# Field-pair products with a tower on one Trainium2 core: one array shape for the diagonals, blocks and tower steps moved in TensorE's row, and a last layer in two halves

### What does this kernel compute?

```
e = stack([tbl_f[ids[:, f]] for f in range(40)], axis=1)     # 512 x 40 x 64
for each pair p = (i < j) of the 40 fields:                  # 780 pairs
    z[:, p] = sum_e (e[:, i] @ W[p])[:, e] * e[:, j][:, e]   # W: 780 x 64 x 64
h = concatenate([z, dense_ctx], axis=1)                      # 512 x 796
h = maximum(h @ W_top1 + b_top1, 0)                          # 796 x 512
h = maximum(h @ W_top2 + b_top2, 0)                          # 512 x 256
y = h @ W_top3                                               # 256 x 1
```

### Which lines change?

- Diagonals: the weights are padded with zeros to 64x128 (`wd_sb` goes from 320 to 640 KB), so that a diagonal has the shape of a fill; DVE multiplies it in one instruction. Its sum takes four column groups in place of three.
- Blocks: from block 6 on, `item_slot` goes up to three slots back to the nearest slot behind a sum. It moves blocks 9, 13, 15, 17, 18 and 19 (from slots 38, 82, 110, 142, 160, 178 to 36, 81, 107, 141, 157, 175).
- Tower steps: `EARLY_AT` has new slots, three pairs among them (131, 164, 187).
- Folds: `FOLD_LAG` 10 to 8, so every folded sum from slot 92 to slot 197 stands two slots earlier; `FOLDS_AFTER` ends 5, 4, 3, 0 in place of 3, 6, 0, 0.
- Last layer: two column groups of 256 samples, in `xp` and `zp`; ACT copies one half, DVE the other, and two DMAs store them.

```
-FOLDS_AFTER = [0]*22+[2,4,0,3,4,3,3,6,0,0]
+FOLDS_AFTER = [0] * 22 + [2, 4, 0, 3, 4, 3, 5, 4, 3, 0]
-FOLD_LAG = 10
+FOLD_LAG = 8
-    return max(FIRST_SLOT[k] - (1 if k < 4 else 2), FIRST_SLOT[k - 1])
+    at = max(FIRST_SLOT[k] - (1 if k < 4 else 2), FIRST_SLOT[k - 1])
+    if k >= 6:
+        at = next((n for n in range(at, at - 4, -1) if n - 1 in SUM_SLOT), at)
+    return at
-EARLY_AT = [129, 133, 138, 145, 150, 155, 163, 168, 173, 181, 186, 191]
+EARLY_AT = [131, 131, 135, 142, 148, 153, 164, 164, 169, 182, 187, 187]
-        wd_sb = sb("wd_sb", [P, NB // 2, D])
+        wd_sb = sb("wd_sb", [P, NB // 2, P])
...
-                    pe.matmul(u[D:P, n % UR, 0, :], wd_sb[0:D, m, :], xt[0:D, (k - 1) % XR, :], start=True, stop=True)
-                    pe.matmul(u[0:D, n % UR, 1, :], wd_sb[D:P, m, :], xt[D:P, k % XR, :],
-                              start=True, stop=True).then_inc(u_filled, 1)
+                    for a in range(2):
+                        rows = slice(a * D, a * D + D)
+                        mm = pe.matmul(u[:, n % UR, a, :], wd_sb[rows, m, :], xt[rows, (k - 1 + a) % XR, :],
+                                       start=True, stop=True)
+                    mm.then_inc(u_filled, 1)
...
-                    dve.tensor_tensor(prod[D:P, n % PR, 0, :], u[D:P, n % UR, 0, :], xt[D:P, (k - 1) % XR, :],
-                                      ALU.mult).then_inc(prod_ready, 1)
-                    dve.tensor_tensor(prod[0:D, n % PR, 0, :], u[0:D, n % UR, 1, :], xt[0:D, k % XR, :],
-                                      ALU.mult).then_inc(prod_ready, 1)
+                    dve.wait_ge(x_ready, k + 1)
+                    dve.tensor_tensor(prod[:, n % PR, :, :], u[:, n % UR, :, :],
+                                      xt[:, (k - 1) % XR:(k - 1) % XR + 2, :], ALU.mult).then_inc(prod_ready, 1)
...
-            pe.matmul(y_ps, w3_sb[:, 0:1], h2_sb[:, 0, :], start=True, stop=False)
+            for c in range(2):
+                pe.matmul(y_ps[c], w3_sb[:, 0:1], h2_sb[:, 0, c * B // 2:(c + 1) * B // 2], start=True, stop=False)
...
+            dve.wait_ge(y_mm, 1)
+            dve.tensor_copy(y_sb[1], y_ps[1]).then_inc(y_ready, 1)
```

More of the change, by code:

```diff
@@ L119, in outputs @@
             out.append(([(AT["cell", 2 * m + 1, m, 0], a)], [(4 * m + a, 4 * m + 2 + f) for f in range(2)]))
-        out.append(([(AT["diag", 2 * m + 1, m, 0], 0)], [(4 * m + 2, 4 * m + 3), (4 * m, 4 * m + 1)]))
+        out.append(([(AT["diag", 2 * m + 1, m, 0], 0)], [None, (4 * m, 4 * m + 1)]))
+        out.append(([(AT["diag", 2 * m + 1, m, 0], 1)], [(4 * m + 2, 4 * m + 3), None]))
     return out
@@ L197 @@
 DENSE_ROW = (NBANK - 1) * P + P - DENSE
[L199 to L202, removed]
+DONE = {n: n + 1 for n in range(NS)}
 def batch_done(b):
@@ L246 @@
 EARLY = 3
-EARLY_AT = [129, 133, 138, 145, 150, 155, 163, 168, 173, 181, 186, 191]
+EARLY_AT = [131, 131, 135, 142, 148, 153, 164, 164, 169, 182, 187, 187]
 WARM = 5
-WIDE_AT = 199
 RED = 4
@@ L319, in program @@
         h2_sb = prod[:, 2, :, :]
-        y_sb = prod[0:1, 3, 0, :]
+        y_sb = [prod[32 * c:32 * c + 1, 3, 0, 0:B // 2] for c in range(2)]
         zeros = prod[:, PR - 1, :, :]
@@ L327, in program @@
         h1_ps = [u[:, (NS - 3 + m // 2) % UR, m % 2, :] for m in range(M1)]
-        h2_ps, y_ps = u[:, (NS - 1) % UR, :, :], xp[0:1, :]
+        h2_ps = u[:, (NS - 1) % UR, :, :]
+        y_ps = [xp[0:1, 0:B // 2], zp[32:33, 0:B // 2]]
         warm_ready = sem("warm_ready")
@@ L427, in _ @@
                     load_wide(j)
-            sp.wait_ge(y_ready, 1)
-            sp.dma_start(out, y_sb).then_inc(stored, 16)
-            sp.wait_ge(stored, 16)
+            sp.wait_ge(y_ready, 2)
+            for c in range(2):
+                sp.dma_start(out[:, c * B // 2:(c + 1) * B // 2], y_sb[c]).then_inc(stored, 16)
+            sp.wait_ge(stored, 32)
         @block.gpsimd
@@ L554, in _ @@
             act.wait_ge(y_mm, 1)
-            act.activation(y_sb, y_ps, ACT.Copy).then_inc(y_ready, 1)
+            act.activation(y_sb[0], y_ps[0], ACT.Copy).then_inc(y_ready, 1)
         @block.tensor
@@ L696, in _ @@
                 fill(n)
-                if n in EARLY_AT:
-                    early_step(EARLY_AT.index(n))
+                for e in range(M1 * EARLY):
+                    if EARLY_AT[e] == n:
+                        early_step(e)
                 for group in GROUPS:
@@ L725, in _ @@
             pe.wait_ge(h2_act, 1)
-            pe.matmul(y_ps, w3_sb[:, 0:1], h2_sb[:, 0, :], start=True, stop=False)
+            for c in range(2):
+                pe.matmul(y_ps[c], w3_sb[:, 0:1], h2_sb[:, 0, c * B // 2:(c + 1) * B // 2], start=True, stop=False)
             pe.wait_ge(h2_dve, 1)
-            pe.matmul(y_ps, w3_sb[:, 1:2], h2_sb[:, 1, :], start=False, stop=True).then_inc(y_mm, 1)
+            for c in range(2):
+                mm = pe.matmul(y_ps[c], w3_sb[:, 1:2], h2_sb[:, 1, c * B // 2:(c + 1) * B // 2], start=False, stop=True)
+            mm.then_inc(y_mm, 1)
         @block.vector
@@ L838, in diag_weights @@
 def diag_weights(w, order):
-    got = np.zeros((P, NB // 2, D), w.dtype)
+    got = np.zeros((P, NB // 2, P), w.dtype)
     for m in range(NB // 2):
-        got[:D, m] = pair_weight(w, order, 4 * m, 4 * m + 1)
-        got[D:, m] = pair_weight(w, order, 4 * m + 3, 4 * m + 2)
+        got[:D, m, D:] = pair_weight(w, order, 4 * m, 4 * m + 1)
+        got[D:, m, :D] = pair_weight(w, order, 4 * m + 3, 4 * m + 2)
     return got
@@ L851, in top_rows @@
             for c, pair in enumerate(pairs):
+                if pair is None:
+                    continue
                 got[bank * P + 32 * g + rows[g] + c] = w[pair_number(order, *pair)[0]]
```

### What did one profiled run look like?

How to read it: one execution, slowest core, us unless ns; L and a number is a source line. 1 busy time by engine, 2 the same in 40 slices (tenths; PEclk the granted TensorE clock), 3 DMA queues, 4 the chain that set the end, 5 groups by cost and what they waited for, 6 DMA issues and landing times.

```text
span 342.4 us, 5226 instructions
## 1 busy us (share of the span) xinstructions
PE 327.8 (96%) x1622; PEld 113.5 (33%) x1622; DVE 267.7 (78%) x254; ACT 200.1 (58%) x1140; POOL 218.4 (64%) x172
## 2 busy tenths in 40 slices
PE   7888979999999998999999999999999899999997
PEld 3243233333333332333233323333333233233342
DVE  3988799787887878888998998878989869879030
ACT  1454723333132689458999986659967738656131
POOL 5666456646555654557896789889977697676000
PEclk9999999999999999999999999999999999999999
DMA  7745321312312222021851220203203000000000
GB/s 187 271 151 185 99 79 19 113 23 80 113 42 61 82 53 83 15 81 44 277 164 39 85 88 0 79 12 100 75 1 109 17 0 2 0 1 0 2 1 0
DMA packets 11325, 24.25 MB, mean 71 GB/s; under 512 B 3601, under 2 KB 4369, under 8 KB 11170
## 3 DMA queue, kind: packets, MB, share of 16 engines
q1 hardware_dynamic: 7058, 19.72, 17.5%
q0 software_dynamic: 4096, 4.20, 6.0%
q10 hardware_dynamic: 144, 0.00, 0.0%
HBM read 23.91 MB, written 0.00 MB: 70 GB/s over the span
## 4 chain that ended last, share of the span: by engine, by line
PE 76%; ACT 9%; POOL 6%; DMA 4%; issue 3%; DVE 2%; SPq 0%; POOLq 0%
PE u L625 36%; PE zp L646 16%; PE u L613 6%; PE u L682 4%; ACT prod L511 4%; POOL gath L446 4%; PE xp L589 3%; PE xp L660 3%; ACT xq_part L495 3%; POOL prod L454 2%; PE xp L572 2%; PE u L721 2%; DMA gath<-in_tbl,ids_sb 2%; PE u L602 2%; DMA late<-in_small 1%
## 5 line engine op out<-in xcount | busy, mean ns | idle before, releaser
L784 DVE TENSOR_TENSOR prod<-u,xq_part 128x1024 f32<-128x1024 f32 x148 | 173.9, 1217 | 29.9 <-PE u L625 27.3
L446 POOL DMA_INDIRECT gath<-in_tbl,ids_sb x128 | 124.3, 971 | 80.4 <-DMA gath<-in_tbl,ids_sb 47.2
L625 PE MATMUL u<-xt,w_ring 64*128 64x512 f32 x632 | 160.5, 616 | 3.7 <-ACT xt L489 2.5
L511 ACT ACTIVATE prod<-prod 128x64 f32<-128x64 f32 x512 | 122.7, 242 | 22.9 <-DVE prod L765 14.6
L454 POOL TENSOR_TENSOR prod<-prod 128x1024 f32<-128x1024 f32 x40 | 94.0, 2370 | 16.8 <-DVE prod L784 16.6
L511 ACT ACTIVATION_READ_ACCUMULATOR prod<-prod 128x1 f32 x512 | 96.2, 188 | 0.9 <-issue 0.9
L625 PEld LDWEIGHTS u<-xt,w_ring 64*128 64x128 f32 x632 | 54.0, 185 | 96.2 <-issue 48.5
L646 PE MATMUL zp<-prod,sel_sb 128*32 128x512 f32 x492 | 63.4, 600 | 1.6 <-POOL prod L454 1.6
L495 ACT ACTIVATE xq_part<-xt 32x512 f32<-32x512 f32 x72 | 45.2, 627 | 1.8
L765 DVE TENSOR_TENSOR prod<-u,gath 128x1024 f32<-128x1024 f32 x32 | 38.9, 1216 | 4.7 <-PE u L613 4.7
L489 ACT ACTIVATE xt<-xp 128x512 f32<-128x512 f32 x20 | 11.9, 593 | 51.7 <-PE xp L572 36.8
(11 more groups left out here) (39 smaller groups left out, 113.9 us busy)
## 6 DMA issues: line engine op xcount, KB each, us to landing
w_ring<-in_w_cell SPq DMA_DIRECT2D x20, 512.0 KB
late<-in_ids_small SPq DMA_DIRECT2D x4, 512.0 KB, 4.9
gath<-in_tbl,ids_sb POOLq DMA_INDIRECT x128
wide_w<-in_w_wide SPq DMA_DIRECT2D x8, 256.0 KB
late<-in_w_top SPq DMA_DIRECT2D x1, 1792.0 KB, 9.6
late<-in_small SPq DMA_DIRECT2D x3, 512.0 KB
late<-in_small SPq DMA_DIRECT2D x2, 256.0 KB
late<-in_w_top SPq DMA_DIRECT2D x1, 512.0 KB, 8.9
```

Source lines behind the costliest of these rows:

```text
L446: pool.indirect_dma_start(gath[:, place, t, half, :], None, tables[f], bass.IndirectOffsetOnAxis(ap=ids_sb[:, t, f:f + 1], axis=0),).then_ ...
L511: total = act.activation(part, part, ACT.Copy, accum_out=zw_sb[:, t, 2 * HF * j + pair:2 * HF * j + pair + 1])
L625: mm = pe.matmul(u[:, n % UR, a, :], w_ring[rows, q % RW, at * P:(at + 1) * P], xt[rows, moving % XR, :], start=True, stop=True)
L784: dve.tensor_tensor(prod[:, n % PR, :, :], u[:, n % UR, :, :], x, ALU.mult).then_inc(prod_ready, 1)
```

### How fast was the old version?

| | us |
|---|---|
| median of three runs | 344.07 (342.62 to 344.12) |
| profiled execution | 344.23 |
| its span | 342.4 |
| PE busy | 327.8 |
| DVE busy | 267.7 |
| POOL busy | 218.4 |
| ACT busy | 200.1 |

### What was expected?

PE was taken to set the time, except where DVE paces long fill runs and one sum waits for POOL. Terms -3.9 -1.6 +0.3 +0 -0.3 = -5.5 on 344.2 gave 338.7 us; range 336.9 to 341.6.

### Did it help?

| us | before | after |
|---|---|---|
| median of the compared runs | 343.65 (341.74 to 344.65, 10 runs) | 339.49 (337.2 to 341.49, 10 runs) |
| profiled execution | 344.23 | 338.66 |
| its span | 342.4 | 336.6 |

What follows compares the result with a forecast made beforehand.

Steps and rivals of the forecast that it cites:

- what DVE takes back: Where DVE sets the pace, part of PE's saving returns as waits: 0.4 at three places, 0.6 behind 230 us.
- block 19: Late block on PE: would wait 0 to 0.6 us for its gather's second half, priced +0.3.
- the start: Kernel start: larger weight load +0.3 and DVE's saving on an early diagonal -0.3, together 0.
- the blocks' 1.2: Six blocks moved from between fills to behind sums on PE: 6 x 0.2 us saved, -1.2.
- DVE is the next bound: Rival, 12%: half of PE's 4.9 comes back as waits on DVE; time 340.8 to 341.
- The wait goes, -1.6: PE's sum at 274.24 us no longer waits for POOL, its fold now ahead of the last gather's second half.
- waits of 0.27: Fills on PE starting at DVE's 1.13 us instead of 0.86; expected to number 20 to 25.
- The tower steps, -1.2: Tower steps on PE: not in front of sums, but three pairs save 3 x 0.4 us.
- The rival that had them in front of sums: Rival, 2%: all nine single stops for tower steps on PE vanish, 9 x 0.3 more; time 336.0.
- The sign that I had named: Start check: DVE's first product behind the last small table stands within 0.5 us of its place before.
- I leave it: Profiled execution of before, 0.16 us above the runs' median: less than runs differ, so no correction.
- The padding's loads: Padded diagonals' longer weight loads on PE taken as covered, costing nothing; rival, 4%: not covered, +2.2 us, 340.9.

Runs made afterwards that it cites:

- e10: Kernel before plus thrown-away matmuls in three idle PE places at the start; median 342.54 us, ratio 0.9983.
- e5: Changed kernel with the blocks back between fills at their old slots; median 340.80 us, ratio 0.9885.
- e9: Kernel before with only the new FOLD_LAG of 8 and the new FOLDS_AFTER; median 338.84 us, ratio 0.9853.
- e3: Changed kernel with FOLD_LAG 10 again, so all tower steps stand directly in front of sums; median 342.03 us, ratio 0.9978.
- e2: Changed kernel with the diagonals' weights loaded behind the third small table; median 339.54 us, ratio 0.9836.
- e6: Changed kernel with the tower steps back at their old slots; median 340.96 us, ratio 0.9889.
- e7: Changed kernel with POOL's old row of folds, the lag still 8; median 344.03 us, ratio 1.0004.
- e4: Changed kernel with the old 64x64 diagonals, two DVE instructions and three column groups in their sums; median 339.58 us, ratio 0.9887.
- e8: Changed kernel with thrown-away matmuls in three idle PE places and the diagonals' weights loaded later; median 337.22 us, ratio 0.9801.
- e1: Changed kernel with three thrown-away matmuls in PE's idle stretch before block 5; median 338.70 us, ratio 0.9859.

### Why was the prediction right, and where its steps were not?

The time was right, and so were POOL's wait, the margin of the tenth fold, the steps' real place and the last layer. Four of the terms were mis-sized (what DVE takes back, lag and folds, block 19, the start), the execution summed against held a stop that was no part of the kernel, and all this cancelled. In order, measured for forecast: PE's own work without the lag -4.27 for -4.9, what DVE takes back +2.24 for +1.0, lag and folds -2.94 for -1.6, block 19 0 for +0.3, the start +1.24 for 0, the last layer -0.26 for -0.3, time outside the span +0.2 for 0, and -1.8 that before alone lost in its profiled execution (285.69 against 283.91 in e10, 1.4 of it the accident). Single terms are off by up to 1.8, yet together they miss by 0.1: that the time came out at 338.66 beside 338.7 was luck.

**"What DVE takes back", +1.0: mis-sized.** The edits to PE's row, without lag and folds, cut its own work by 4.27 (276.77 to 272.50) and added 2.24 of waits (4.21 to 6.45). I had put the loss on three places and two or three later fills. The later fills were two (slots 161 and 179), as I had it; what I missed lies ahead of them: a block that leaves the midst of a run joins two runs, and the blocks' 1.2 came back in full (e5). Of the diagonals' 2.45 the late three and the last gave 0.4 in place of 1.2. This is the rival "DVE is the next bound": over half of what PE saved came back, and -2.03 was left where the rival had -2.45. It did not show in the time because lag and folds gave more. (The rival's own time holds a +0.6 that it does not work out; with the forecast's other terms it comes to 340.2.) I took a change of shape for pure loss, and it was also the pause in which DVE caught up.

**"The wait goes, -1.6": right, but it was only half of its edit.** The same lag also put sums into the runs at DVE's pace (0.8 less of waits, e9) and beside two tower steps (0.4, and 0.2 for one run of fills fewer). I had moved the sums in POOL's account and left them where they were in DVE's. Lag and folds alone give 2.9 of the 5.0 from slot 10 to the last layer.

**Block 19, +0.3: nothing.** Its gather landed 1.5 behind the last issue, where I had allowed 2.98. The waits of 0.27 number 15, not 20 to 25: from 13 the lag took four away, and the edits to PE's row brought six (nine in e9, fifteen in after).

**The tower steps, -1.2: right, but 0.8 as an edit of their own.** Two of the old slots meet sums once the lag is 8, so 0.4 of the 1.2 comes with the lag (276.77 holds it). The rival that had them in front of sums was priced at 336.0. In e3 they stand so, and it is 2.7 slower than after from slot 10 on, though not with the same lag of the sums.

**"The start is 0": wrong, +1.24 in the profiled execution.** DVE did give its 0.3 (0.39 earlier at block 5). The bounds that I gave knew only a load and DVE. But PE waits there, and what it no longer does lengthens its idle stretch, behind which the clock fell. The sign that I had named could not show it: DVE's first product behind the last small table moved by 0.38 only (51.20 to 50.82), within the 0.5, because its fills were already written; DVE's next pair of products stands 1.24 later (53.77 to 55.01). Of the six profiles with the new diagonals and without fillers five (after, e2, e5, e6, e7) show a fall, behind the idle stretch before block 5 or block 2 or both; the three with the old diagonals (before, e4, e9) show none. In the timed runs it is a matter of how often: with the new diagonals and no fillers 4 of 44 runs were at 1.0, with the old ones 25 of 63. That the longer stretch is the whole reason is not shown: e3 idled 2.77 before block 5 and kept its clock, and e9, whose start is that of before, had five of six runs at full clock where before had 17 of 51.

**"I leave it", of the profiled execution's place among the runs.** It lay by the median for two reasons that cancelled: full clock (342.06 is the median there) and 1.4 lost to the accident of DVE. A sum made against it took the accident for the kernel's own and full clock for the usual state. That error and the start's are of one size, opposite in sign.

**The padding's loads: covered, as taken.** 632 fills and 40 padded matmuls both take a median of 589 ns, and the diagonal costs 0.86. The Trainium skill (TensorE: Matmul & The Clock Gate, LDWEIGHTS) says that a load's time goes with its columns, and the trace agrees that it grows (131 ns for 64 columns, 185 for 128); it never stood in the way here.

### What carries over to other kernels?

Before pricing a saved piece of one engine's row, look at what the other engine does in that piece: where fills run in a row at 1.13 and not 0.86, a pause is free, and removing it was worth nothing (e5), while sums put into the long runs (the lag) saved 0.8 of waits. Measure the smallest part of a change by itself: two constants, the lag and the row of folds, gave here by the median what the whole gave. Where an engine waits at the start of a kernel, work taken from it may only lengthen its idle stretch and cost it the clock; thrown-away matmuls there, with one load moved, gave 2.3 us (e8). And check the profiled execution itself for a stop that nothing explains, and compare runs at one mean granted clock.

### What did the runs show of the hardware?

Nothing in the profile of before had shown this: ten idle stretches of PE, of 2.16 to 3.15 us, in six profiles, were followed by half clock (1.2 GHz), six times for 3.4 us and, behind the four ahead of block 2 (e1, e2, e5, e6), for 6.8 us. Behind the program's start none of the stretches of 1.97 or less was, and one of 2.31 (in three profiles) and one of 2.77 were not: the length alone does not decide. A block's 48 lookup products take 7.0 instead of 5.37 then. In the profiles a mean clock of 0.995 is one fall of 3.4 us (after) and 0.985 one of each length (e2, e5, e6); the kernel's time comes in steps of about 1.6 and 2.7 us (342.06, 343.66, 346.4 for before).

A change of array shape cost 0.10 us on each neighbouring fill in these traces. The Trainium skill (TensorEngine Tiling (Array Packing), Key Properties) says that changing the tiling mode drains TensorE, and gives no price; the trace's is 0.2 for a piece put between fills. A block behind a sum adds only its own 0.59: the sum takes 1.00 with a block behind it (276.63 to 277.63) and 1.00 with a fill behind it (220.03 to 221.02 in before), so six moved blocks saved 1.19 of PE's own work.

The 1.24 us stop of DVE, with its fill written, came once in twelve profiles; its cause is open.
